# A two-layer model with a mixture of experts: the experts' tiles planned in two lists, seven shared-expert units behind them, and another order for the last layer

## The diff under test

- Chunks 0 to 5 (`C1`) are enough for a first list of 17 tiles (`N1`): whole tiles of 256 rows only. A second plan, after chunk 7, makes the other 22. The plan runs twice, and its arrays lie in the space of `XN` chunks 1 to 5, so that the first plan can be made during attention. Fetches, copies and gelus of tiles still wait for the end of attention.
- The 17 first tiles are put in order by `arrange`, together with attention, routing and one shared unit (`NS` 5 to 1); the other 22 keep the fixed loop. Seven shared units stand behind the tiles.
- `gelu` is a stage of its own in the order, with its function table.
- The last layer is ordered by longest chain too, with offsets `FIRST2`; the offsets `FIRST` are others.
- The gather of a chunk comes, in the order, after the combination (`cmb`) of the chunk before.
- Where the simulation has TensorE idle for over 1 us, matmuls on constants, whose result nobody reads, are put in (`fill`).

```diff
@@ -21,7 +21,11 @@
 TR = 256
 TB = TR // 128
 NT = (2 * T) // TR + E - 1
-NS, LAG, NF, CAP, GB = 5, 3, 6, T, 6
+NS, LAG, NF, CAP, GB = 1, 3, 6, T, 6
+
+
+C1 = 6
+N1 = C1 * (2 * CH // TR) - E + 1
...
+    "plan_rows": ("DVE", 3.8, None), "fetch": ("SP", 2.9, None), "load_late": ("SP", 3.0, None), "tw": ("PE", 0.45, None),
+    "up": ("PE", 0.86, None), "rows": ("PE", 0.45, None), "down": ("PE", 0.87, None), "ev": ("DVE", 0.6, None),
+    "gelu": ("ACT", 0.58, "gelu"), "t_up": ("PE", 0.43, None), "t_gelu": ("ACT", 0.4, "gelu"), "t_down": ("PE", 0.43, None),
+    "t_ev": ("DVE", 0.36, None), "xt": ("PE", 0.22, None), "xs": ("DVE", 0.36, None), "store_rows": ("POOL", 0.55, None),
...
 FIRST = {
-    **dict.fromkeys(("spm", "spe",), 10.0),
-    **dict.fromkeys(("kzp", "kza",), 14.0),
-    **dict.fromkeys(("vm", "va",), 154.0),
-    **dict.fromkeys(("mh", "qmt", "qma",), 15.0),
-    **dict.fromkeys(("rtm", "rtl", "rt_sig", "rt_cmp", "rt_tie", "rt_rank", "rt_sum", "rt_out",), -6.0),
-    **dict.fromkeys(("htt", "hta", "dpm", "dpd",), 19.0),
-    **dict.fromkeys(("lc", "ln_sq", "ln_var", "ln_rs", "ln_norm", "ln_mod",), -7.0),
-    **dict.fromkeys(("rms_sq", "rms_var", "rms_rs", "rms_norm",), 9.0)
+    **dict.fromkeys(("mh", "qmt", "qma",), 17.0),
+    **dict.fromkeys(("htt", "hta",), 9.0),
+    **dict.fromkeys(("plan_tiles", "plan_bias", "plan_rows",), -9.0),
...
+    **dict.fromkeys(("fetch", "xt", "xs",), 5.0),
+    **dict.fromkeys(("nrt", "nrd",), 53.0),
+    **dict.fromkeys(("gelu",), -15.0),
+    **dict.fromkeys(("lc", "ln_sq", "ln_var", "ln_rs", "ln_norm", "ln_mod",), -2.0)
 }
 
+IDLE, FILLED, ONE = 1.0, 0.75, 0.215
+
+FIRST2 = {
+    **dict.fromkeys(("gather",), -64.0),
+    **dict.fromkeys(("cmb", "fin1",), -39.0),
...
+    **dict.fromkeys(("km", "kact",), -13.0),
+    **dict.fromkeys(("v1m", "mix5",), 66.0)
+}
+GRAIN2 = 0.03
+
 BEHIND = {"PE": 0.2, "ACT": 0.12, "DVE": 0.1, "POOL": 0.05, "SP": 0.0}
-HOP, SWITCH, GRAIN = 0.08, 1.3, 0.05
+LANDS = {"gather": 2.5, "fetch": 3.0}
+HOP, SWITCH, GRAIN = 0.08, 1.3, 0.1
 
 
 class Ring:
...
-                tail[todo.pop()] = HELD[x[0]][1] + BEHIND[HELD[x[0]][0]] + HOP + max((tail[y] for y in then.get(x, ())), default=0.0)
+                engine, held, _ = cost(x[0], x[1:])
+                tail[todo.pop()] = held + BEHIND[engine] + HOP + max((tail[y] for y in then.get(x, ())), default=beyond.get(x, 0.0))
     return tail
 
 
-def arrange(P, jobs, done, grain=0.0):
+def fill(P, banks, done, since, until):
+
+    for ring, number in banks:
+        k, when = ring.free(done)
+        if until - since > IDLE and k is not None and when <= since:
+            n = P.count.get("fill", 0)
+            P.slot[("fill", n)], P.prior[("fill", n)] = number(k), ring.ends.get(k, ())
+            P.put("fill", n, int((until - since - IDLE / 2) * FILLED / ONE) + 1)
+            return
+
+
+def arrange(P, jobs, done, grain, first, banks=(), more={}):
 
 
 
     free, table, live = {}, None, []
     jobs = [(ready, list(job)) for ready, job in jobs]
-    tail = tails(jobs) if grain else {}
+    tail = tails(jobs, more)
     for x in tail:
-        tail[x] += FIRST.get(x[0], 0.0)
...
-            score = (round((start + switch) / grain), -tail[(stage, *key)]) if grain else start + switch
+            score = (round((start + switch) / grain), -tail[(stage, *key)])
...
-        engine, held, wants = HELD[stage]
+        engine, held, wants = cost(stage, key)
+        if engine == "PE":
+            fill(P, banks, done, free.get("PE", 0.0), end - held)
         for ring, what, wkey, ends in takes:
             k, _ = ring.free(done)
...
+        done[(stage, *key)] = end = end + LANDS.get(stage, BEHIND[engine])
         table = wants or table
         x[2] = end + HOP
         x[3] = next(x[1], None)
...
@@ -363,21 +403,45 @@
         for k in range(4):
             yield stage("scatter", c, k, after=[("dpd", c)])
 
-    def plan():
-        yield stage("plan_tiles", after=[("dpd", NCH - 1), ("woh", NB - 1)])
-        for t in range(NF):
-            yield stage("fetch", t)
-
-    def plan_more():
-        yield stage("plan_bias", after=[("plan_tiles",)])
-        yield stage("plan_rows")
+    def plan(n):
+        made = NCH if n else C1
+        yield stage("plan_tiles", n, after=[("dpd", made - 1)] + [("vm", c) for c in range(1, 6)] + [("pjm", c, k) for c in range(1, 6) for k in range(2)])
+        yield stage("plan_bias", n, after=[("vecs",)])
+        if n:
+            yield stage("plan_rows", after=[("woh", NB - 1)])
+
+    def fetches(n):
+        for t in range(n, N1 + NF, NF):
+            yield stage("fetch", t, after=[("woh", NB - 1), ("plan_tiles", int(t >= N1))] + [("scatter", (NCH if t >= N1 else C1) - m, k) for m in (1, 2) for k in range(4)]
+                        + ([("down", "t", t - NF, 3)] if t >= NF else []))
+
+    def tile_rows(t):
+        yield stage("xt", t, takes=[(RR, "xt", (t,), ("xs", t)), (XS, "xs", (t,), ("up", "t", t, 3))],
+                    after=[("fetch", t)] + ([("up", "t", t - 1, 2)] if t else []))
+        yield stage("xs", t)
+
+    def tile_up(t):
+        for k in range(4):
+            yield stage("up", "t", t, k, takes=[(RR, "up", ("t", t, k), ("gelu", "t", t, k)), (GF, "gf", ("t", t, k), ("down", "t", t, k))],
+                        after=[("xs", t), ("plan_bias", 0)] + ([("up", "t", t - 1, 3)] if t else []))
+
+    def gelu(kind, u):
+        for k in range(4):
+            yield stage("gelu", kind, u, k, after=[("up", kind, u, k)])
+
+    def tile_down(t):
+        for k in range(4):
+            yield stage("down", "t", t, k, takes=[] if k else [(RR, "down", ("t", t), ("ev", "t", t))],
+                        after=[("gelu", "t", t, k)] + ([("down", "t", t - 1, 3)] if t else []))
+        yield stage("ev", "t", t)
+        yield stage("store_rows", t, after=[("store_rows", t - 1)] if t else [])
 
     def load_late():
         yield stage("load_late", after=[("woh", NB - 1)])
 
     def turn_weights():
         for n in range(6):
-            yield stage("tw", n, takes=[(RR, "tw", (n,), ("tw_hi", n))], after=[("up", "s", NS - 2, 0)])
+            yield stage("tw", n, takes=[(RR, "tw", (n,), ("tw_hi", n))], after=[("up", "s", NS - 1, 3)])
 
     def shared_units(ring, cs, after=()):
         blocks = [(c, k) for c in cs for k in range(4)]
@@ -390,7 +454,7 @@
                     yield stage("rows", c, takes=[(ring, "rows", (c,), ("rw", c)), (WTS, "wts", (c,), ("down", "s", c, 3))])
             if n >= LAG:
                 c, k = blocks[n - LAG]
-                yield stage("down", "s", c, k, takes=[(ring, "down", ("s", c), ("ev", "s", c))] if k == 0 else [])
+                yield stage("down", "s", c, k, takes=[(ring, "down", ("s", c), ("ev", "s", c))] if k == 0 else [], after=[("gelu", "s", c, k)])
 
     def shared_out(c):
         yield stage("ev", "s", c, after=[("down", "s", c, 3)])
@@ -410,9 +474,12 @@
                                         weighted(b, 0), weighted(b, 1), divide(b, 0), divide(b, 1), residual(b))]
         jobs += [(0.0, j) for j in (norm2(c), route(c), dispatch(c))]
     over = [("woh", b) for b in range(NB)]
-    jobs += [(0.0, j) for j in (load_late(), plan(), plan_more(), turn_weights(), shared_units(RR, range(NS), over),
-                                *(shared_out(c) for c in range(NS)))]
-    arrange(P, jobs, {(s, *key): 0.0 for s, *key in P.steps}, GRAIN)
+    jobs += [(0.0, j) for j in (load_late(), plan(0), plan(1), turn_weights(), shared_units(RR, range(NS), over),
+                                *(shared_out(c) for c in range(NS)), *(gelu("s", c) for c in range(NS)), *(fetches(n) for n in range(NF)))]
+    for t in range(N1):
+        jobs += [(0.0, j) for j in (tile_rows(t), tile_up(t), gelu("t", t), tile_down(t))]
+    arrange(P, jobs, {(s, *key): 0.0 for s, *key in P.steps}, GRAIN, FIRST,
+            [(RR, lambda k: k), (RE, lambda k: 2 + 2 * k)], {("fetch", N1): 3.75 * (NT - N1)})
 
...
-
-    rows_in(0)
-    blocks = [(t, k) for t in range(NT) for k in range(4)]
+        put("xs", t)
+
+    rows_in(N1)
+    blocks = [(t, k) for t in range(N1, NT) for k in range(4)]
     for n in range(len(blocks) + LAG):
         if n < len(blocks):
             t, k = blocks[n]
             take(RU, "up", "t", t, k, end=("gelu", "t", t, k))
             take(GF, "gf", "t", t, k, end=("down", "t", t, k))
             put("up", "t", t, k)
...
@@ -453,7 +522,7 @@
     SZ, SD, AA, BZ, HF, KK, RA, UT, YO, ON = (Ring(range(n)) for n in (4, 4, 3, 3, 6, 3, 3, 2, 3, 2))
 
     def mixer(c):
-        yield stage("gather", c, takes=[(GOT, "got", (c,), ("cmb", c))])
+        yield stage("gather", c, takes=[(GOT, "got", (c,), ("cmb", c))], after=[("cmb", c - 1)] if c else [])
         yield stage("cmb", c, after=[("ev", "s", c)])
         yield stage("fin1", c, takes=[(ON, "on", (c,), ("fin_bk", c))])
         yield stage("fin2", c, takes=[(BK, "fin2", (c,), ("moe_x", c))])
@@ -499,8 +568,8 @@
```

(151 more changed lines are left out.)

37 lines of the change are left out of this document (23 added, 14 removed).

## The program it belongs to

```python
def _L0_attn_ref(x, w_q, w_k, w_v, w_o, norm_w):
    ...
    scores = jnp.einsum('brknd,bkmd->brknm', q5, k) / scale
    causal = jnp.tril(jnp.ones((n, n), dtype=bool))
    ...
    return x + s @ w_o

def _L0_ffn_ref(x, gate_w, bias, up_w, up_b, down_w, down_b, sw_up, sb_up, sw_down, sb_down):
    ...
    scores = jax.nn.sigmoid(xf @ gate_w + bias)
    top_scores, top_idx = jax.lax.top_k(scores, K)
    ...
    up = jnp.einsum('th,ehi->tei', xf, up_w) + up_b
    hact = jax.nn.gelu(up, approximate=False)
    eo = jnp.einsum('tei,eih->teh', hact, down_w) + down_b
    combined = jnp.einsum('teh,te->th', eo * 0.1, w)
    shared = (jax.nn.gelu(xf @ sw_up + sb_up, approximate=False) @ sw_down + sb_down) * 0.1
    out = (shared + combined).reshape(b, s, h)
    out = out / (jnp.max(jnp.abs(out), axis=-1, keepdims=True) + 1e-06)
    return out

def _L1_attn_ref(x, ...):
    xn = _rmsnorm(x, g_sio)
    ...
    y = _linear(h, w_y, b_y) * _silu(_linear(xn, w_yact, b_yact))
    x = x + y
    xn2 = _rmsnorm(x, g_ffn)
    hid = _linear(xn2, w_fc, b_fc) * _silu(_linear(xn2, w_fcact, b_fcact))
    return x + _linear(hid, w_out, b_out)

def _L1_ffn_ref(x, W_r, W_k, W_v, mu_r, mu_k):
    ...
    out = r * jnp.einsum('btc,dc->btd', k_act, W_v)
    ...

h = _layernorm(x, axis=-1) * (1 + ca) + sa
x = x + ga * _L0_attn_ref(h, ...)
h = _layernorm(x, axis=-1) * (1 + cb) + sb
x = x + gb * _L0_ffn_ref(h, ...)
...
h = _layernorm(x, axis=-1) * (1 + ca) + sa
x = x + ga * _L1_attn_ref(h, ...)
h = _layernorm(x, axis=-1) * (1 + cb) + sb
x = x + gb * _L1_ffn_ref(h, ...)
```

## Where the time went without the edit

| | before |
|---|---|
| time, median of 3 (lowest to highest) | 883.69 us (881.92 to 887.5) |
| profiled execution: its time / its span | 890.66 / 888.9 us |
| TensorE busy | 781.9 us, 88% |
| VectorE / ScalarE / GpSimd busy | 54% / 56% / 40% |
| chain that ended last, share of TensorE | 63% |
| mean granted clock of TensorE | 0.918 |

### One profiled run, no edit

One profiled execution on the slowest core, in us unless ns is written; L12 is line 12 of the kernel. 1 busy time (PEld: TensorE's weight loads), 2 busy tenths in 40 slices (PEclk: granted clock), 3 DMA queues, 4 the chain that ended last, 5 costly groups with the idle time before them and its releaser, 6 DMA issues.

```text
span 888.9 us, 12294 instructions
## 1 busy us (share of the span) xinstructions
PE 781.9 (88%) x3668; PEld 469.2 (53%) x3668; DVE 476.1 (54%) x1830; ACT 493.7 (56%) x746; POOL 356.0 (40%) x540
## 2 busy tenths in 40 slices
PE   4989999999889889779999999999286999998982
PEld 3444444444435345458679999996142434443430
DVE  3398988887786684423612222221137777545631
ACT  1757855868566555653335555553126847677661
POOL 6326553544344646444601111115537743223121
PEclk9998999999989888777899999999577999999995
DMA  9970000000000000200257777731101100000000
GB/s 289 380 276 1 1 1 1 1 1 0 1 1 7 25 19 22 83 24 30 66 163 212 212 211 212 214 125 48 41 15 38 42 25 24 13 12 13 1 22 13
DMA packets 59710, 64.16 MB, mean 72 GB/s; under 512 B 6330, under 2 KB 42524, under 8 KB 59644
## 3 DMA queue, kind: packets, MB, share of 16 engines
q1 hardware_dynamic: 53266, 49.84, 18.2%
q0 software_dynamic: 6320, 13.53, 5.0%
q10 hardware_dynamic: 58, 0.02, 0.0%
HBM read 35.18 MB, written 28.18 MB: 71 GB/s over the span
## 4 chain that ended last, share of the span: by engine, by line
PE 63%; DVE 12%; issue 10%; ACT 6%; POOL 3%; another core or an unknown queue 3%; DMA 1%; POOLq 0%; SPq 0%; DVEq 0%; ACTq 0%
PE PS L960 10%; PE PS L949 8%; PE PS L823 4%; DVE JK L1152 4%; PE PS L861 3%; PE PS L766 3%; PE PS L772 2%; PE PS L1016 2%; PE PS L946 2%; PE PS L846 2%; PE PS L1023 2%; PE PS L832 2%; PE PS L863 2%; PE PS L778 2%
## 5 line engine op out<-in xcount | busy, mean ns | idle before, releaser
L1152 DVE CUSTOM_DVE_ANT_0 JK<-PS,CM 128x256 bf16<-128x256 f32 (+1 forms) x512 | 147.9, 352 | 21.3 <-PE PS L823 20.7
L1589 ACT ACTIVATE GF<-PS,UB 128x256 f32<-128x256 f32 x156 | 73.8, 473 | 78.0 <-PE PS L949 78.0
L949 PE MATMUL PS<-XS,WU 128*128 128x256 f32 x312 | 94.5, 387 | 0.5 <-DVE XS L1333 0.5
L960 PE MATMUL PS<-WD,GF 128*128 128x128 f32 x624 | 94.4, 275 | 0.0
L960 PEld LDWEIGHTS PS<-WD,GF 128*128 128x128 f32 x624 | 91.0, 191 | 6.1
L823 PE MATMUL PS<-KZ,QS 128*128 128x512 f32 x192 | 85.5, 504 | 7.2 <-DVE MX L1152 4.2
L1726 POOL TENSOR_SCALAR_AFFINE_SELECT PA<-PA 128x256 f32<-128x256 f32 x128 | 49.3, 410 | 87.2 <-ACT PA L1543 86.1
L1735 POOL DMA_INDIRECT expert_rows<-five,IU x64 | 64.2, 1004 | 42.2 <-DVE IU L1257 21.0
L1740 POOL DMA_DIRECT2D expert_out<-YT x39 | 21.1, 542 | 141.8 <-DVE YT L1344 141.8
L1333 DVE COPY XS<-PS 128x256 f32<-128x256 f32 x39 | 16.6, 425 | 110.1 <-PE PS L936 110.1
L1752 POOL DMA_INDIRECT got<-expert_out,IG x64 | 63.7, 995 | 21.0 <-issue 18.6
(11 more groups left out here) (266 smaller groups left out, 1620.0 us busy)
## 6 DMA issues: line engine op xcount, KB each, us to landing
expert_rows<-five SPq DMA_DIRECT2D x16, 1024.0 KB, 12.8
WU<-in_L_ffn_up_w SPq DMA_DIRECT2D x39, 256.0 KB, 2.8
WD<-in_L_ffn_down_w SPq DMA_DIRECT2D x39, 256.0 KB, 3.2
XT<-expert_rows SPq DMA_DIRECT2D x39, 128.0 KB, 3.1
expert_out<-YT POOLq DMA_DIRECT2D x39, 128.0 KB, 2.0
PA<-in_L_attn_x SPq DMA_DIRECT2D x8, 256.0 KB, 5.4
out<-yo SPq DMA_DIRECT2D x8, 256.0 KB, 2.3
expert_rows<-five,IU POOLq DMA_INDIRECT x64
```

What stands on the lines that cost most here:

```text
L949: pe.matmul(bk[:, 0:TR], WU[u % NF][:, f], XS[slot["xs", u]][:, :], start=True, stop=True).then_inc(sems["up"], 1)
L960: m = pe.matmul(bk[:, b], g[:, b], wd[:, k, :], start=(k == 0 and t == 0), stop=(k == 3 and t == TB - 1 and kind == "t"))
L1152: m = dve.tensor_tensor_reduce(JK[n % 2][:, s], bk[:, s], CM[:, 256 - wd:256] if wd == 128 else CM[:, 0:256], -1.0, 3.0e38, ALU.add, ALU.m ...
L1589: act.activation(GF[slot["gf", kind, u, k]][:, 0:n], bank("up", kind, u, k)[:, 0:n], ACT.Gelu, bias=bias).then_inc(sems["gelu"], 1)
```

## Forecast, written ahead of the run

The prediction took TensorE to bound the kernel: 367.5 us to attention's end, 199 to the tiles' end and 284 behind make 850.5 us profiled, less some 7 to the median: 843 us, range 824 to 860.

## Timing with the edit

Run time went down by 4.8%.

The changed kernel takes 841.71 us (median of 4, 836.84 to 845.51) beside 882.81 us (median of 4) for the kernel before: ratio 0.9519, 95% interval 0.9479 to 0.9559. In this and the later sections a median and its range are over all executions of a kernel, while a ratio leaves out those over 1.5% above the fastest of the same kernel, which belong to a slower state.

A forecast was written before the change was run, and what follows sets the result against it.

The forecast's parts named there:

- TensorE bounds the kernel, so what is won is its idle and slow time: Whole kernel: TensorE holds 63% of the chain that ended last; its idle or slow time can be won in two places.
- From attention's end to tile end 199 us instead of 237, attention unchanged: Attention's end (367.5 us) to the tiles' end: 6 + 20 + 5 + 8 + 152 + 8 make about 199 us.
- A pause between gathers ends a stall, some 20 us: Behind the tiles: the chain stands still 17.9 us while gathers follow without a gap; pausing between them saves about 20.
- 5 us for work at half clock and 9 us for better order there and near the end: Behind the tiles: about 5 us less for half clock, 9 less for better order; near the end TensorE busy 12.5 of 20.
- The four moved units cost 33 us behind the tiles: Four shared units move from ahead of the tiles to behind them, adding 33 us to the 285 us there.
- The sum: Whole kernel: 367.5 + 199 + 284 = 850.5 us profiled, some 7 us above the median: about 843 us.
- The way to a slower time that had been named: Held-up first 17 tiles lose 20 us, stall kept, attention loses 15: about 890 us; slower by over 1% 0.03.

## Afterwards

### Why the prediction was right in its sum, and where its steps missed

**The main cause.** The kernel became 41 us faster (882.81 to 841.71 us) by two parts that need each other: the experts' tiles planned in two lists, and another order of the last layer. Planning the tiles in two lists lets them start while the last chunks are still routed: with a single list, everything else as changed, the kernel took 875.79 us and the tiles ended at 595.1 instead of 567.0 us. The new order of the last layer takes TensorE's idle time out of the stretch behind the tiles (from the end of the last tile, called tile end here, to the end of the span): with the old order put back, everything else as changed, the kernel took 880.64 us and the stretch 309.4 instead of 274.9 us. So taking out the one costs 34 us and taking out the other 39, nearly the whole gain each time, and the two don't add up. The four shared-expert units that move behind the tiles join them. Before, they gave TensorE work while routing ran; the two lists put tiles in that place, and the units are free to fill the waits behind, which only the new order lets them do. Moved alone in the kernel before, they made it slower, 916.46 us beside 881.7; the order alone in the kernel before, with no unit moved, made it 866.06 us beside 882.62. That the units are the joint is argued from these times: both parts with the units left ahead were not run.

**"TensorE bounds the kernel, so what is won is its idle and slow time."** Right in sum. Its idle time in the whole span fell from 107.0 to 71.0 us (888.9 less 781.9 busy, 841.9 less 770.9), and the mean clock went from 0.918 to 0.941. But the place is nearly all behind the tiles, where it was idle for 58.4 us before and 25.3 us after; ahead of tile end it was idle for 48.6 and 45.7 us, with 7.6 us of fillers (matmuls on constants, whose result nobody reads) counted as busy after.

**"From attention's end to tile end 199 us instead of 237, attention unchanged."** Tile end was forecast at 367.5 + 199 = 566.5 us and came at 567.0. Both terms were wrong and their errors cancelled. Attention's last write came at 393.7 us, 26 us later than before (367.6). One part of this is routing that the new order pulls in among attention. Of the updates of the routing counts, one for each chunk, four stood ahead of attention's end before and six do now: the sixth came at 402.6 us, 35 us behind attention's end, and comes at 366.9 now, and the first plan, which needs it, starts at 369.9 us, 24 us ahead of attention's end. Another part is the clock: from 300 us to attention's end TensorE had 0.73 of its clock instead of 0.82. The fillers took 7.6 us of TensorE up to attention's end. Routing is not the whole of it: with only the four units moved and no other change, attention's last write came at 382.7 us, 15 us late, though again only four updates stood ahead of it. How the 26 us divide was not separated. From there to tile end it took 173.3 us, not 199, with TensorE busy for 168.7 of them at a clock of 1.00. The step that failed is to add routing behind attention's end and at the same time to leave attention as long as it was: work that a static order may place on either side of a milestone has to be counted in the sum, and the milestone not held fixed.

**"A pause between gathers ends a stall, some 20 us."** Half right, and by another way. The change puts each gather after the combination of the chunk before, but that line orders the simulation and makes no semaphore wait: on the chip the second chunk's gather follows the first at the usual pace (transfers at 579.01 and 580.26 us). What it changes, with the offsets, is the fixed order of GpSimd: two chunks' gathers stand ahead of its first layer norm instead of three. At the first chunks VectorE was held for 6.3 us instead of 17.0, and the first update of the layer's sum came 26.2 us after tile end instead of 37.3. A true wait by semaphore, added to the changed kernel (which then took 833.41 us), brought that to 21.0 us and the stretch behind the tiles from 274.9 to 267.9, so unbroken gathers do hold the other engines. But 11 us of an earlier start are not 11 us of time: in the kernel before, the true wait brought the first update 17 us forward (37.3 to 20.4) and the kernel took 883.85 us beside 882.62: all of it was given back later.

**"5 us for work at half clock and 9 us for better order there and near the end."** Mis-sized. The new order as a whole, with its place for the gathers, was worth 34.5 us with seven units behind the tiles (309.4 to 274.9) and 21.3 us with three (284.1 to 262.8, put alone into the kernel before, which then took 866.06 us). The three terms of the forecast that belong to it, 20 for the stall, 5 and 9, add up to 34, which meets the 34.5 by luck: the weight was put on the stall, whose removal alone won nothing in the kernel before, and not on the order, which has to give at least what the stall does not. The hint was in the profile of before: in the last 30 us TensorE was busy for only 9.9 us, VectorE for 5.4 and ScalarE for 8.6, the sign of a single chunk's chain running out alone. Before, the eight chunks' stores went from 738.5 to 880.9 us; now all of them are issued between 813.6 and 834.2 us.

**"The four moved units cost 33 us behind the tiles."** Right for the old order: alone in the kernel before, the move made that stretch 32.7 us longer (284.1 to 316.8). With the new order three and seven units differ by 12.1 us (262.8 to 274.9; the seven-unit kernel also has the separate gelu stage and the fillers), so under this order the units do fill waits. TensorE's idle time behind the tiles is 12.8 us less with them (38.1 to 25.3), and its mean clock there is higher (0.92 to 0.96), so that their work also takes less time.

**The sum.** Behind the tiles 284 us were forecast and 274.9 measured: 284.1 before, less 21.3 for the order, plus 12.1 for the units under that order. The 12.1 is itself the difference of two of these numbers, so this is a division and no check. The step missed is that the two are not independent: TensorE work and its idle time were added as if the units could not fill the waits. The span was forecast at 850.5 us and was 841.9. Then 7 us were taken off, but those are the distance from the profiled execution's time to the median (890.66 and 883.69 us); from its span, which had been summed, it was 5.2 (888.9). This time the two distances were 1.9 and 0.2 us. So 843 us stood beside 841.71 measured by errors that cancel, not because each step was known: attention's end was off by 26 us, the stretch from there to tile end by 26 the other way, and the stretch behind by 9.

**The way to a slower time that had been named** had three parts. Engines, table loads and extra matmuls holding up the first tiles did not show: between attention's end and tile end TensorE was idle for 4.6 us, and none of the fillers ran there. The stall stayed in part, as said above. The third, 15 us lost in attention, did come, with 26 us. The fillers are few: 58 records of matmuls, 52 of them ahead of attention's end (7.6 us busy) and 6 in the last 30 us (0.8 us), so they are no part of what was won behind the tiles. What they do to attention and to the clock was not tested.

**Still open.** How the gain of the new order divides between the longest chain, the offsets and the gathers' place in it was not separated, and the changed kernel was not run without the fillers. Nor is it known what holds the other engines while gathers run unbroken. Instructions arriving late are one idea. The Trainium skill ("Runtime: NRT & Kernel Launch", section "Instruction fetch mechanics") says that each engine fetches its instructions by a DMA queue of its own. The trace does not bear it out: in the kernel before no packet of an instruction queue was moved from 612 to 650 us, neither during the hold (625 to 642 us) nor as it ended.

### What to carry to other kernels

When a static schedule ends with one chunk's chain alone, shown by the last tens of microseconds with every engine mostly idle and by stores spread over the whole stretch, an order by longest remaining chain, here with offsets, can bring the ends of all chunks together; it was worth 21 to 34 us of 285 here. Whether independent work placed as a filler fills anything depends on the order: the same four units cost 33 us under one order and 12 under the other. An early start for one kind of work pays when it frees other work that can wait; moving the units without it cost 35 us. Matmuls on constants count as busy: of 45.5 us in one stretch 21.0 were such. A dependence that exists only in the scheduler is no wait on the chip; look for the gap in the trace before counting on it.

### What the runs showed of the hardware

Indirect gathers issued by GpSimd without a break, eight per chunk at 1.25 us each, hold engines that wait for none of their data. At the first chunks VectorE started 17.0 us after the end of the matmuls that it needed in the kernel before, with three chunks' gathers in a row, 6.3 us in the changed kernel with two, and 3.5 us with one and a wait behind it. ScalarE shows it too: in the changed kernel its next gelu started at 586.47 us, though the matmuls that it needed had ended at 580.89.

The engines are not held all the time while gathers run: in the kernel before VectorE worked from 619.26 to 624.14 us in the middle of the run. But the hold of the first update of the last layer's input ends only after the run. First the kernel before, then the changed kernel:

```profile
636.90 0.94 POOL L1752 DMA_INDIRECT got<-expert_out,IG  x1 [0.30 <-issue]
...
642.06 0.88 DVE L1383 SCALAR_TENSOR_TENSOR X<-PS,MOD,X 128x256 f32<-128x256 f32 x2 [17.92 <-remote]
```

```profile
589.13 1.23 POOL L1880 DMA_INDIRECT got<-expert_out,IG  x1 [0.30 <-issue]
...
593.16 0.88 DVE L1511 SCALAR_TENSOR_TENSOR X<-PS,MOD,X 128x256 f32<-128x256 f32 x2 [3.62 <-remote]
```

The update starts 4.2 us behind the end of the last gather instruction of the run in the one and 2.8 in the other; in the other four kernels without a true wait it was 3.9 (only the units moved), 4.3 (old order put back), 3.0 (single list) and 3.3 us (new order alone; there its matmuls too had only just ended). Its start goes with the length of the run: 37.1 to 37.3 us after tile end in the three kernels with three chunks in a row, 26.1 to 26.3 in the three with two, and 21.0 and 20.4 in the two with a wait after each.

Executions of the same code also differ by the granted clock: up to tile end nothing differs between the changed kernel and the one with a true wait between gathers, but the end came at 567.0 us in one and 561.2 in the other. In the kernel before and the same with a true wait it came at 604.8 and 596.9. From 300 to 320 us these rows stand for them, first the changed kernel, then the one with the wait:

```profile
300.00:320.00 20.00, 19.55 (x52) 11.29 (x52) 14.88 (x85) 6.67 (x8) 11.87 (x16) 0.50 0.09 27
```

```profile
300.00:320.00 20.00, 16.96 (x51) 8.79 (x49) 14.84 (x85) 6.67 (x8) 12.02 (x16) 0.59 0.08 27
```

The clock has two levels, and a mean of 0.50 means the lower one (1.2 GHz) for the whole stretch; here TensorE got it while busy for 19.55 of 20 us. Ahead of it, from 280 to 300 us, it had been busy for 15.75 of 20. A difference of 6 to 8 us between two single profiles of this kernel is therefore no evidence about an edit by itself.
